# The decayed scan of a two-layer model: the suffix decay of k and three block copies change engines, the inversion works on half widths, and a table places the items of a step

## The edit

- In each level VectorE does the scaling of `kx`, right behind that of `kpq`, and GpSimd no longer takes part in the levels. The block of the three largest levels (16, 32, 64) is copied into `nm` by ScalarE, in 4, 2 and 1 pieces, in place of VectorE's masked copy.
- The products and VectorE operations of the inversion (`b_y`, `b_z`) work on the 64 of 128 columns that are not zero, the last ones on 64 rows too. The tile `Tm` is doubled and updated in place (it replaces `TM0`).
- `c_r` turns v with a transpose into `psU`, ScalarE copies it to a new tile `V`, and VectorE adds `psR` and `V`. Before, a product with the identity was accumulated in `psR`, and ScalarE copied that.
- The table `AT` gives the place of every item, in place of spans and lengths. The last `b_z` comes at the end of the step.
- In the shared expert, the rows of the routed experts are weighted, gated and added to x ahead of the block's end (`routed`). The combining at the end has two operations for each tile in place of five.

```diff
...
+            def routed(n):
+
+                dve.wait_ge(s_yg[n % 4], 32 * (n // 4 + 1))
+                cd.done(dve.tensor_scalar(y[:, n % 2, :], yg[:, n % 4, 0, :], K.cw[:, 0, n:n + 1], None, ALU.mult))
+                cd.settle(dve)
+                dve.scalar_tensor_tensor(y[:, n % 2, :], yg[:, n % 4, 1, :], K.cw[:, 1, n:n + 1], y[:, n % 2, :], ALU.mult, ALU.add).then_inc(s_r, 1)
+                dve.wait_ge(s_r, n + 1)
+                cd.done(dve.tensor_tensor(y[:, n % 2, :], y[:, n % 2, :], K.gates[:, 0, 1, :], ALU.mult))
+                cd.settle(dve)
+                cd.done(dve.tensor_tensor(K.x[:, n, :], K.x[:, n, :], y[:, n % 2, :], ALU.add))
+                cd.settle(dve)
+
             def combine(n):
                 t = n % TPB
-                dve.wait_ge(s_yg[n % 4], 32 * (n // 4 + 1))
-                dve.tensor_scalar(y[:, n % 2, :], psY[t][:, :], K.gate[:, n:n + 1], None, ALU.mult).then_inc(s_e, 1)
+                dve.scalar_tensor_tensor(y[:, n % 2, :], psY[t][:, :], K.gate[:, n:n + 1], K.gates[:, 0, 1, :], ALU.mult, ALU.mult).then_inc(s_e, 1)
                 dve.wait_ge(s_e, n + 1)
-                for j in range(2):
-                    cd.done(dve.scalar_tensor_tensor(y[:, n % 2, :], yg[:, n % 4, j, :], K.cw[:, j, n:n + 1], y[:, n % 2, :], ALU.mult, ALU.add))
-                    cd.settle(dve)
-                cd.done(dve.tensor_tensor(y[:, n % 2, :], y[:, n % 2, :], K.gates[:, 0, 1, :], ALU.mult))
+                cd.done(dve.tensor_tensor(K.x[:, n, :], K.x[:, n, :], y[:, n % 2, :], ALU.add))
                 cd.settle(dve)
-                dve.tensor_tensor(K.x[:, n, :], K.x[:, n, :], y[:, n % 2, :], ALU.add).then_inc(s_x, 1)
...
+                    if tb < TBN and u == NSET - 2 and i < 2:
+                        for t in ([0, 1], [2, 3])[i]:
+                            routed(tb * TPB + t)
...
-        LENGTH = {"a_level": 2, "b_y": 2, "b_z": 2, "c_r": 2, "c_o": 2, "c_out": 3}
         AHEAD = {"a": 0, "s": -1, "b": -2, "c": -3}
-        SPAN = {"a": (0.0, 1.0), "s": (0.25, 0.75), "b": (0.0, 1.0), "c": (0.0, 1.0)}
+        AT = {
+            "a_start": -0.04, "a_diag": 0.0, "a_level": (0.15, 0.205, 0.27, 0.39, 0.55, 0.66, 0.77), "a_end": 0.82, "a_out": 1.04,
+            "s_block": tuple(0.2 + 0.035 * n for n in range(BS)), "s_back": 0.7,
+            "b_y": (0.05, 0.50, 0.80), "b_z": (0.24, 0.61, 1.22), "b_t": (0.29, 0.67, 1.35),
+            "c_r": 0.16, "c_u": 0.26, "c_o": 0.385, "c_s": 0.56, "c_sum": 0.59, "c_norm": 0.665, "c_out": 0.815,
+        }
 
         def merged(parts):
 
-            out = []
-            for which, items in enumerate(parts):
-                length = [LENGTH.get(v[0], 1) for v in items]
-                lo, hi = SPAN[items[0][0][0]]
-                out += [(lo + (hi - lo) * (sum(length[:i]) + length[i] / 2) / sum(length), which, v) for i, v in enumerate(items)]
-            return [v for _, _, v in sorted(out, key=lambda z: z[:2])]
+            place = lambda v: AT[v[0]][v[1]] if len(v) > 1 else AT[v[0]]
+            return sorted((v for items in parts for v in items), key=place)
...
+        def first(a, i):
+
+            return a.rearrange("p (n t s) -> p n t s", t=2, s=LEVELS[INV[i]])[:, :, 0, :]
...
-                T = Tm[:, :, :] if i else TM0[:, j % 2, :, :]
                 for h in range(G):
-                    ins = pe.matmul(psB[0][:, h, :], nm[:, j, h, 0, :], T[:, h, :], start=True, stop=True)
+                    ins = pe.matmul(psB[0][:, h, 0:HP], nm[:, j, h, 0, :], first(Tm[:, j % 2, h, :], i), start=True, stop=True)
...
-                    lhs, rhs = (T[:, h, :], Y[:, h, :]) if i < NB - 1 else (Y[:, h, :], T[:, h, :])
-                    ins = pe.matmul(psB[1][:, h, :], lhs, rhs, start=True, stop=True)
+                    if i < NB - 1:
+                        ins = pe.matmul(psB[1][:, h, 0:HP], T[:, h, :], Y[:, h, :], start=True, stop=True)
+                    else:
+                        ins = pe.matmul(psB[1][0:HP, h, 0:HP], Y[:, h, :], T[:, h, HP:], start=True, stop=True)
...
-                pe.wait_ge(s_S.sem, s_S.of(m - NQ))
+                pe.wait_ge(s_S.sem, s_S.of(m - 1))
+                for h in range(G):
+                    ins = pe.transpose(psU[:, h, :], X[:, j, 3, h, :], K.ident[:, :])
+                ins.then_inc(s_Vp.sem, 1)
                 pe.wait_ge(s_kp.sem, s_kp.of(m * (NL + 1) + NL))
                 pe.wait_ge(s_or.sem, s_or.of(m - 1))
                 for h in range(G):
-                    pe.matmul(psR[:, h, :], X[:, j, 3, h, :], K.ident[:, :], start=True, stop=False)
-                    ins = pe.matmul(psR[:, h, :], kpq[:, j, 0, h, :], St[:, j * G + h, :], start=False, stop=True)
+                    ins = pe.matmul(psR[:, h, :], kpq[:, j, 0, h, :], St[:, j * G + h, :], start=True, stop=True)
...
+            def a_level(m, c, j, l):
+                s = LEVELS[l]
+                if s < BLOCK:
+                    return
+                act.wait_ge(s_L.sem, s_L.of(m * (NL + 1) + l + 1))
+                after(act, K.idle, s_Lc.sem, s_Lc.of(m * (NL + 1) + l))
+                for p in range(P // (2 * s)):
+                    rows, cols = slice(2 * s * p, 2 * s * p + s), slice(2 * s * p + s, 2 * s * (p + 1))
+                    dat = psL[(l + 1) % 2][rows, :, :].rearrange("p g (e n s) -> p g e n s", e=2, s=s)[:, :, :, p, :]
+                    ins = act.activation(nm[rows, j, :, :, cols], dat, ACT.Copy)
+                ins.then_inc(s_Lc.sem, 1)
...
-                act.wait_ge(s_Rp.sem, s_Rp.of(m))
-                act.wait_ge(s_Up.sem, s_Up.of(m - 1))
-                act.activation(R[:, :, :], psR[:, :, :], ACT.Copy).then_inc(s_R.sem, 1)
+                act.wait_ge(s_Vp.sem, s_Vp.of(m))
+                act.wait_ge(s_R.sem, s_R.of(m - 1))
+                act.activation(V[:, :, :], psU[:, :, :], ACT.Copy).then_inc(s_V.sem, 1)
...
-            def a_level(m, c, j, l):
-                s = LEVELS[l]
-                n = P // (2 * s)
-                pool.wait_ge(s_L.sem, s_L.of(m * (NL + 1) + l + 1))
-                after(pool, K.idle, s_kp.sem, s_kp.of(m * (NL + 1) + l))
-                if l == 0:
-                    pool.wait_ge(s_kc.sem, s_kc.of(m))
-                view = half(kx[:, :, :], s, 0)
-                whole = (tot[l][:, :, :] if l else X[:, j, 2, :, :]).rearrange("p g (n t) -> p g n t", t=2)[:, :, :, 1]
-                pool.tensor_tensor(view, view, bc(whole, 3, [P, G, n, s]), ALU.mult).then_inc(s_kx.sem, 1)
...
                 old = (tot[l][:, :, :] if l else X[:, j, 2, :, :]).rearrange("p g (n t) -> p (g n) t", t=2)
                 view = kpq[:, j, :, :, :].rearrange("p e g (n t s) -> p e (g n) t s", t=2, s=s)[:, :, :, 1, :]
+                if l:
+                    cd.settle(dve)
+                if l == NL - 1:
+                    cd.done(dve.tensor_tensor(tot_end[:, j, :], old[:, :, 0], old[:, :, 1], ALU.mult))
+                dve.tensor_tensor(view, view, bc(bc(old[:, :, 0], 1, [P, 2, G * n]), 3, [P, 2, G * n, s]), ALU.mult).then_inc(s_kp.sem, 1)
+                if l == 0:
+                    dve.wait_ge(s_kc.sem, s_kc.of(m))
+                early = kx[:, :, :].rearrange("p g (n t s) -> p (g n) t s", t=2, s=s)[:, :, 0, :]
+                dve.tensor_tensor(early, early, bc(old[:, :, 1], 2, [P, G * n, s]), ALU.mult).then_inc(s_kx.sem, 1)
                 if l + 1 < NL:
                     cd.done(dve.tensor_tensor(tot[l + 1][:, :, :].rearrange("p g n -> p (g n)"), old[:, :, 0], old[:, :, 1], ALU.mult))
-                else:
-                    cd.done(dve.tensor_tensor(tot_end[:, j, :], old[:, :, 0], old[:, :, 1], ALU.mult))
-                dve.tensor_tensor(view, view, bc(bc(old[:, :, 0], 1, [P, 2, G * n]), 3, [P, 2, G * n, s]), ALU.mult).then_inc(s_kp.sem, 1)
+                if s >= BLOCK:
+                    return
...
-                dve.tensor_tensor(Y[:, :, :], psB[0][:, :, :], bc(mY[:, i, :], 1, [P, G, P]), ALU.mult).then_inc(s_Yc.sem, 1)
+                s = LEVELS[INV[i]]
+                n = HP // s
+                wide = lambda a: a.rearrange("p g (n s) -> p g n s", s=s)
+                dve.tensor_tensor(wide(Y[:, :, :]), wide(psB[0][:, :, 0:HP]), bc(first(mY[:, i, :], i), 1, [P, G, n, s]), ALU.mult).then_inc(s_Yc.sem, 1)
 
             def b_z(m, c, j, i):
                 dve.wait_ge(s_Z.sem, s_Z.of(m * NB + i))
                 if i < NB - 1:
                     if i:
                         dve.wait_ge(s_T.sem, s_T.of(m * (NB - 1) + i - 1))
-                    dve.tensor_tensor(Tm[:, :, :], Tm[:, :, :] if i else TM0[:, j % 2, :, :], psB[1][:, :, :], ALU.subtract).then_inc(s_T.sem, 1)
+                    s = LEVELS[INV[i]]
+                    own = Tm[:, j % 2, :, :].rearrange("p g (n t s) -> p g n t s", t=2, s=s)[:, :, :, 0, :]
+                    dve.tensor_tensor(own, own, psB[1][:, :, 0:HP].rearrange("p g (n s) -> p g n s", s=s), ALU.subtract).then_inc(s_T.sem, 1)
                 else:
```

(51 more changed lines are left out.)

## The computation

```python
# layer 0, second half
moe_out = jnp.einsum('te,eth->th', C, expert_out)            # two routed experts per token
shared  = jax.nn.sigmoid(x @ Wsg) * _swiglu(x, Sg, Su, Sd)
x = x + gb * (moe_out + shared)

# layer 1, first half: 16 heads of 128, one state S (128x128) per head
def step(S, inp):
    qt, kt, vt, gt, bt = inp
    S = S * jnp.exp(gt)[..., :, None]
    u = (vt - jnp.einsum('bhk,bhkv->bhv', kt, S)) * bt[..., None]
    S = S + kt[..., None] * u[..., None, :]
    ot = jnp.einsum('bhk,bhkv->bhv', qt, S)
    return (S, ot)
o = rmsnorm(o, o_norm_w) * jax.nn.sigmoid(go)
o = o.reshape(B, T, H * D) @ Wo
```

## Where the time went without the edit

| what | value |
|---|---|
| median of 3 runs | 5510.2 us (5501.58 to 5516.76) |
| the profiled execution | 5509.82 us, span 5508.1 us |
| TensorE (PE) busy | 4634.6 us, 84% |
| VectorE (DVE) busy | 3082.7 us, 56% |
| GpSimd (POOL) busy | 1843.5 us, 33% |
| ScalarE (ACT) busy | 1746.5 us, 32% |
| scan, first to last level product | 3222.3 to 5333.9 us |

### One profiled run, no edit

The page is one execution under the profiler, slowest core; times in us unless marked ns, Lnnn a source line. Parts: engine busy times, 40 slices in busy tenths (PEclk is TensorE's granted clock), DMA queues, the critical chain, the costliest instruction groups (busy, mean ns, idle before and its releaser), DMA issues. The chain is left out here.

```text
span 5508.1 us, 73049 instructions
## 1 busy us (share of the span) xinstructions
PE 4634.6 (84%) x21219; PEld 2781.6 (50%) x21219; DVE 3082.7 (56%) x4996; ACT 1746.5 (32%) x3105; POOL 1843.5 (33%) x3382
## 2 busy tenths in 40 slices
PE   8958888887798999699999957878788888887877
PEld 4522222224464444444444446666666666666664
DVE  4454454433211111289999966666666666666654
ACT  2324434443232000288888821111111111111112
POOL 0000000001210000044444445565556665655550
PEclk9979999999899999799999968999999999999998
DMA  4251322305323000033333342222222222222221
GB/s 168 76 142 28 89 61 82 104 1 169 105 65 130 23 23 15 19 100 110 116 117 115 109 132 63 64 65 70 64 67 71 64 68 68 73 64 64 64 52 46
DMA packets 728995, 430.45 MB, mean 78 GB/s; under 512 B 171632, under 2 KB 677104, under 8 KB 727216
## 3 DMA queue, kind: packets, MB, share of 16 engines
q1 hardware_dynamic: 562112, 322.04, 20.3%
q10 hardware_dynamic: 158400, 78.66, 5.0%
q0 software_dynamic: 8240, 27.01, 1.6%
HBM read 241.21 MB, written 186.38 MB: 78 GB/s over the span
## 5 line engine op out<-in xcount | busy, mean ns | idle before, releaser
L2003 PE MATMUL d_psL<-d_kpq,d_kx 128*128 128x128 f32 x3072 | 471.5, 300 | 308.5 <-POOL d_kx L2170 259.7
L2003 PEld LDWEIGHTS d_psL<-d_kpq,d_kx 128*128 128x128 f32 x3072 | 402.4, 204 | 409.1 <-issue 272.0
L724 DVE TENSOR_REDUCE a_mx<-a_psS 128x1 f32<-128x512 f32 (+3 forms) x640 | 366.6, 607 | 406.7 <-PE a_psS L634 241.9
L1781 DVE SCALAR_TENSOR_TENSOR p_acc<-p_pre,p_cw,p_acc 128x512 f32<-128x512 f32 x576 | 557.9, 969 | 42.3 <-DVE p_acc L1781 3.3
L695 ACT ACTIVATE a_pT<-a_psT 128x512 f32<-128x512 f32 (+3 forms) x640 | 321.7, 531 | 300.9 <-PE a_psT L655 295.1
L2170 POOL TENSOR_TENSOR d_kx<-d_kx,d_tot 128x256 f32<-128x256 f32 x384 | 313.9, 817 | 248.4 <-PE d_psL L2003 186.3
L2240 DVE COPY_PREDICATED d_nm<-d_mT,d_psL 128x512 f32<-128x512 uint8 x448 | 389.9, 870 | 0.0
L612 POOL TENSOR_SCALAR_AFFINE_SELECT a_pT<-a_pT 128x128 f32<-128x128 f32 x256 | 73.9, 294 | 861.9 <-ACT a_pT L695 861.0
L2185 POOL TENSOR_TENSOR d_inv<-d_inv,d_tmp 32x14 f32<-32x14 f32 (+6 forms) x896 | 309.7, 346 | 70.2
L2183 POOL TENSOR_TENSOR d_tmp<-d_inv,d_blk 32x14 f32<-32x14 f32 (+6 forms) x896 | 315.0, 352 | 50.4
L632 PE MATMUL a_psS<-a_k,a_q 128*128 128x512 bf16 (+3 forms) x640 | 225.0, 367 | 98.3 <-DVE a_mx L724 54.0
(11 more groups left out here) (326 smaller groups left out, 9472.9 us busy)
## 6 DMA issues: line engine op xcount, KB each, us to landing
kda_scr<-p_ob SPq DMA_DIRECT2D x320, 256.0 KB, 2.6
d_X<-kda_scr ACTq DMA_DIRECT2D x300, 256.0 KB, 4.0
xs_scr<-a_zeros SPq DMA_DIRECT2D x17, 2048.0 KB, 17.0
nb_scr<-d_nm SPq DMA_DIRECT2D x64, 256.0 KB, 2.3
d_TM<-tm_scr SPq DMA_DIRECT2D x64, 256.0 KB, 3.0
d_TB<-tb_scr SPq DMA_DIRECT2D x64, 256.0 KB, 3.3
qk_scr<-q_parts SPq DMA_DIRECT2D x8, 1536.0 KB, 6.9
a_q<-qk_scr SPq DMA_DIRECT2D x48, 256.0 KB, 5.5
```

The lines of the kernel that those rows point to most:

```text
L724: dve.tensor_reduce(mx[:, i % 2, j * 4 + qb, c:c + 1], psS[n % 2][:, 0:keys(i, qb, c)], AX, ALU.max).then_inc(s_mx.sem, 1)
L1781: ins = dve.scalar_tensor_tensor(acc[:, j0, :], src, cw[:, j0, bass.ds(h, 1), j], acc[:, j0, :], ALU.mult, ALU.add)
L2003: ins = pe.matmul(psL[(l + 1) % 2][:, h, :], (kx[:, h, :] if l else X[:, j, 0, h, :]), rhs, start=True, stop=True)
```

## Timing with the edit

The edit saved 7.1% of the run time.

The kernel after takes 5118.05 us (median of 4 runs, 5113.26 to 5119.77), the kernel before beside it 5505.89 us. The ratio is 0.9294, 95% interval 0.9274 to 0.9314: 388 us less.

The account below looks back on a forecast made before the run. A chain of seven levels between TensorE, GpSimd and VectorE bounds a scan step; 3.7 + 1.2 + 1.0 less 1.1 saves 4.8 us, times 64 about 307, plus about 15 from the shared expert: 5190 us, range 5030 to 5340.

Parts of the forecast that it names:

- 15 us forecast for the shared expert: Shared expert: its wait of 19.5 us mostly goes and its tail shortens, about 15 us saved.
- the wait for the scaled k: Scan step: TensorE's largest named wait, for GpSimd's kx, 3.7 us a step, saved by taking GpSimd out of the chain.
- the landing of the inverses: Scan step: TensorE's wait of 1.2 us should go, as GpSimd's inversion ends earlier.
- new waiting: Scan step: about 1.1 us subtracted from the savings, as the levels now hang on VectorE's single queue.
- narrower products on TensorE: Scan step: half the columns of the inversion's products and the slow identity products go, estimated at 1 us of TensorE's work.
- VectorE's load: Scan step: VectorE gains 3.5 us of scalings and an add, loses 4.6, and stays near 21 us.
- The relief: VectorE in a scan step: loses three masked copies of 0.87 and half of six operations of about 0.68, 4.6 us.
- The danger that was named: Scan: levels wait in VectorE's fixed order behind other stages; step grows a microsecond, to about 5575 us; chance of slower 0.09.

## Afterwards

### Why the prediction was right in its direction and short by a sixth

The prediction was 5190 us, 320 us less than before; the kernel takes 5118 us, 388 us less. A scan step was to lose 4.8 us, 3.8 of them idle time of TensorE and 1.0 its work; it lost 5.7, 4.2 of idle time and 1.5 of work. The 15 us forecast for the shared expert came out.

**The main cause.** GpSimd had two jobs in one queue: the scaling of k in every level of the decayed products, for which TensorE waits, and the block inversion, whose result goes through DRAM to the next step. They held each other up. These are GpSimd's waits in 1500 us of the scan before (total us, times, longest):

```profile
POOL d_kx L2170 <- PE d_psL L2003: 469.8, 173, 10.3
...
POOL d_inv L2179 <- DMA d_blk<-nb_scr: 0.7, 2, 0.5
```

GpSimd stood idle ahead of 173 of 322 scalings until TensorE's product came, 10.3 us a step, with the inversion's operations between and behind them in the queue; the inversion hardly ever waited for its own input. In 1400 us of the kernel after it does, so it no longer stands behind other work:

```profile
POOL d_inv L2199 <- DMA d_blk<-nb_scr: 286.1, 51, 8.3
```

With nothing but that scaling moved to VectorE, the kernel took 5279 us, 221 us less than before, and TensorE's idle time in a scan step of 32.9 us fell from 6.4 to 3.6 us. With everything of the change but that move, it took 5481 us, 19 us less, and the step was still 32.8 us. Of the 5.6 us by which that step is longer than that of the kernel after, 3.3 are idle time of TensorE, and 2.3 are its work, at a granted clock of 0.89 in place of 0.99. So the move is needed for nearly all of the gain, and by itself it gives more than half.

**Right: the wait for GpSimd bounds the step, and the landing goes with it.** The prediction put 3.7 us a step on the wait for the scaled k and 1.2 on the landing of the inverses. In the trace these waits are 3.8 and 1.2. In the kernel after, the landing is not waited for at all, and in 27.2 us of a step TensorE waits 0.9 us for the scaled k. The inversion of one unit takes 12.7 us on GpSimd, in place of 16.5 where nothing but the scaling was put back into its queue.

**Missed: the table was given nothing.** The sum counted 1.1 us a step of new waiting because the levels now hang on VectorE's queue, and had no term for the new order. Near the 0.9 us of the kernel after, the 1.1 was right by luck: it is the table that holds this wait down. With the scaling moved alone, TensorE still waited 2.5 us a step for it, and with all of the change but the table 2.7. With the move and the table alone this was 0.5 us, the step went from 29.5 to 27.6 us and the kernel to 5154 us. That is another 132 us (gains of 353 and 221), while the table by itself gave 37. Here the order paid once GpSimd's queue was out of the levels.

**Mis-sized: narrower products on TensorE.** The prediction gave 1.0 us a step to half the columns and to the replaced identity products. They brought 0.4 at most. With full widths put back, TensorE's busy time rose by 0.36 us a step (25.0 to 25.3) and the kernel took 5128 us. A product of 64 columns took 275 ns against 281 for 128, and the weights that it loads are 128 columns wide as before; only the last product, whose weights are narrower too, got clearly shorter (0.68 us for its eight instructions in place of 1.05). TensorE's busy time did fall by 1.5 us a step between the kernels before and after, and 1.1 of this was there with nothing but the scaling moved and the table. The trace of before shows one source: through most of the scan every other step had a mean granted clock of 0.95, and TensorE's work took some 2 us longer in it than at 1.00.

```profile
3664.70:3697.64 32.94, 27.77 (x189) 23.53 (x188) 23.43 (x37) 5.34 (x9) 19.93 (x43) 0.95 0.27 74
3697.64:3730.58 32.94, 25.52 (x183) 21.40 (x182) 23.39 (x38) 5.34 (x9) 19.87 (x41) 1.00 0.26 69
```

These are two successive steps of the kernel before (start and end, length, busy time of TensorE, its weight loads, VectorE, ScalarE and GpSimd; the clock is the third figure from the end, 1.00 for the level of 2.4 GHz and 0.50 for that of 1.2). Closer to, in another step of the kernel before, first the wait and then the clock:

```profile
4022.31 1.15 PE L2022 MATMUL d_psB<-d_TM,d_nm 128*128 128x128 f32 x8 [1.53 <-DMA d_TB<-tb_scr]
```

```profile
4018.00:4020.00 2.00, 2.00 (x11) 1.28 (x10) 0.00 (x0) 0.00 (x0) 1.99 (x2) 1.00 0.09 26
4020.00:4022.00 2.00, 0.78 (x8) 0.54 (x6) 1.29 (x2) 1.18 (x2) 0.00 (x0) 1.00 0.80 240
4022.00:4024.00 2.00, 1.69 (x14) 1.70 (x15) 0.13 (x1) 0.01 (x1) 0.00 (x0) 0.94 0.42 131
4024.00:4026.00 2.00, 2.00 (x10) 2.00 (x11) 2.00 (x3) 0.00 (x0) 0.00 (x0) 0.50 0.11 13
```

TensorE idled for 1.53 us until the inverses landed, was busy again from 4022.3 us on, and then the clock fell to its lower level (0.50). In the kernel after, without that wait, 43 of 50 steps had 1.00. That the wait is what lowers the clock was not tried apart from the rest.

**Near in total, partly by luck, and without weight: VectorE's load.** Seven scalings and one add were put at 3.5 us; they take 6 times 0.463 and 0.713 and, for the add, 0.714, so 4.2 us. The relief was put at 4.6 us, with three masked copies at the mean of 0.87 us; the three that moved were the short ones (0.69 to 0.72 us each in the trace of before; those of the two smallest blocks take 1.3). Half the width shortened the six operations of the inversion from 0.67 to 0.71 us to 0.41 to 0.43, not to half, so the relief was about 3.7 us. VectorE still ends at 21.5 us a step, near the 21 forecast. The sum had no term for two other operations that got shorter: the first scaling of k and q (1.33 to 0.74 us), which no longer runs beside GpSimd's, and one in the norm (1.01 to 0.69). But the relief was hardly needed: with no relief at all VectorE worked 24.3 us of a step of 27.6. The relief, the new way of adding v and the shared expert's part are together worth 35 us (5154 to 5118), 15 of which the trace finds in the shared expert, as the prediction said.

**The danger that was named** (VectorE in its fixed order becomes the serial bottleneck) did not come true with the table; without it, the remaining 2.5 to 2.7 us a step of waiting for the scaled k were of that kind.

What is not settled: how the remaining 20 us divide between ScalarE's copies, the half widths and the new way of adding v; only the half widths were put back (10 us). Nor was it tried apart how much of the waiting for the scaled k came from the order in GpSimd's queue, and how much from GpSimd and VectorE slowing each other while both scaled.

### What to carry to other kernels

An engine with two jobs of different urgency in one queue can bound a loop although it rests for a good part of it (GpSimd was busy 902 of 1500 us); look at what stands in front of the awaited operation in its queue, and not only at its busy share. An order of the items that brings little may bring more once such a queue is out of the loop: here it was worth 37 us ahead of the move and 132 behind it. A busy share of 88% on the engine that took over the work was no obstacle here, with its items in the order of the table: the step was 27.6 us, and 27.2 with that engine relieved.

### What the runs showed of the hardware

**Narrower data hardly shortened a product; narrower weights did.** Timeline of the kernel after (start, length, engine, line; `x8` are the eight instructions of four heads; behind the operation stands the size of the weights, and for a product then that of its result):

```profile
4000.14 0.97 PEld L2038 LDWEIGHTS d_psB<-d_Tm,d_nm 128*128 128x128 f32 x8
4000.17 1.08 PE L2038 MATMUL d_psB<-d_Tm,d_nm 128*128 128x64 f32 x8
...
4001.09 1.13 PE L2020 MATMUL d_psL<-d_kpq,d_X 128*128 128x128 f32 x8
...
4025.39 0.54 PEld L2050 LDWEIGHTS d_psB<-d_TT,d_Y 128*64 128x64 f32 x8 [0.17 <-issue]
4025.39 0.68 PE L2050 MATMUL d_psB<-d_TT,d_Y 128*64 128x64 f32 x8
...
4026.33 1.05 PE L2009 MATMUL d_psL<-d_one,d_qk 128*128 128x1 f32 x8 [0.26 <-ACT d_kxT L2137]
```

Eight products with 128 columns of weights take 1.13 us with 128 columns of data, 1.08 with 64 and 1.05 with one; their loads take 0.97. With 64 columns of weights they take 0.68 us, and their loads 0.54. The Trainium skill, page "TensorE: Matmul & The Clock Gate", section "LDWEIGHTS (loading the stationary operand)", says that the time of a load goes with the columns of the weights and not with the contraction; the trace agrees in the trend for the columns (0.97 to 0.54); the contraction is 128 in all these rows.

**GpSimd and VectorE slow each other.** VectorE's scaling by beta takes 0.69 us in the kernel before, with GpSimd at rest, and in the kernel after it runs beside GpSimd's two large products and takes 1.42 us (timelines, before and then after):

```profile
4020.99 0.69 DVE L2247 TENSOR_TENSOR d_nm<-d_nm,k_beta 128x512 f32<-128x512 f32 x1
```

```profile
4021.91 1.49 POOL L2190 TENSOR_TENSOR d_qk<-d_X 128x512 f32<-128x512 f32 x1
...
4022.53 1.42 DVE L2275 TENSOR_TENSOR d_nm<-d_nm,k_beta 128x512 f32<-128x512 f32 x1
...
4023.36 1.48 POOL L2214 TENSOR_TENSOR d_Sd<-d_St,d_tot_end 128x512 f32<-128x512 f32 x1
```

GpSimd's state product took 1.04 us before and 1.48 here. Where both engines scaled at once in the kernel before, it was VectorE's scaling of k and q that took longer in the first level (1.33 us, and 0.69 with nothing but GpSimd's scaling moved to VectorE). In a later level it was GpSimd's, with 1.18 us, where the next one, with none of VectorE's scalings beside it, took 0.64:

```profile
4001.59 0.68 DVE L2233 TENSOR_TENSOR d_kpq<-d_kpq,d_tot 128x512 f32<-128x512 f32 x1
4001.62 1.18 POOL L2170 TENSOR_TENSOR d_kx<-d_kx,d_tot 128x256 f32<-128x256 f32 x1 [0.96 <-PE d_psL L2003]
...
4005.55 0.64 POOL L2170 TENSOR_TENSOR d_kx<-d_kx,d_tot 128x256 f32<-128x256 f32 x1 [0.28 <-POOL d_inv L2185]
```

The Trainium skill, page "GPSIMD Engine Reference", section "8. Key points", says that GpSimd shares its SBUF interfaces with VectorE and contends with its instructions that have two SBUF inputs; VectorE's operations here have two, and the trace agrees. The collision at the scaling by beta came with the new order: its mean is 1.13 us with the table alone and 0.68 with all of the change but the table. It costs VectorE 0.6 us a step on average (0.68 before, 1.24 after), and the order gained all the same.
